# 16-head attention: packed q and k masked per head, transposes gathered into one PSUM bank

## The diff under test

The weights of q and k are loaded packed, and one pair of matmuls per batch entry projects all heads into `pz`. ScalarE copies both to SBUF (`raw`). For each quad ScalarE and VectorE make q and k from it: `own` has, for every partition, a one in the column of the quad that owns it, and serves as a scale by partition, with a shift by partition beside it. A quad is now heads s, 4 + s, 8 + s and 12 + s. `px` now holds only transposes: the maxima of a quad in its first half and the weighed rows of the quad three before in its second; VectorE reads both and releases the bank once. `peak` has four buffers instead of two. The diff, cut to its core:

```diff
@@ -120,14 +120,21 @@
...
-            pool.memset(h.wq[:, :, :], 0.0).then_inc(clear, 1)
-            pool.memset(h.wk[:, :, :], 0.0).then_inc(clear, 1)
-            pool.memset(h.bq[:, :], 0.0).then_inc(clear, 1)
-            pool.memset(h.bk[:, :], 1.0).then_inc(clear, 1)
             pool.memset(h.v[:, :, :, :, :], 1.0).then_inc(clear, 1)
             pool.memset(h.peak[:, :, :, :, :], 0.0).then_inc(clear, 1)
-            pool.wait_ge(clear, 6)
-            pool.wait_ge(cut, 5)
+            pool.memset(h.eighth[:, :, :], 1.0).then_inc(clear, 1)
...
+            pool.affine_select(out=h.eighth[:, :, :], in_=h.eighth[:, :, :], compare_op=ALU.is_ge, fill=0.0,
+                               base=0, pattern=[[-32, 4], [-8, 4]], channel_multiplier=1).then_inc(cut, 1)
...
+            pool.tensor_tensor(h.own[:, :], h.eighth[:, 0, :], h.eighth[:, 1, :], ALU.add).then_inc(cut, 1)
...
-        self.wq = mem.sb("l0a_wq", [P, heads, row])
-        self.wk = mem.sb("l0a_wk", [P, heads, row])
+        self.wq = mem.sb("l0a_wq", [P, D])
+        self.wk = mem.sb("l0a_wk", [P, D])
         self.wv = mem.sb("l0a_wv", [P, D])
         self.wo = mem.sb("l0a_wo", [P, D])
-        self.bq = mem.sb("l0a_bq", [P, quads])
-        self.bk = mem.sb("l0a_bk", [P, quads])
+        self.bq = mem.sb("l0a_bq", [P, 1])
+        self.bk = mem.sb("l0a_bk", [P, 1])
...
+        self.eighth = mem.sb("l0a_eighth", [P, 4, 4])
+        self.own = mem.sb("l0a_own", [P, 4])
         self.v = mem.sb("l0a_v", [P, 2, 2, heads, row])
-        self.peak = mem.sb("l0a_peak", [P, 2, 2, 4, row])
+        self.peak = mem.sb("l0a_peak", [P, 4, 2, 4, row])
...
+    BEHIND = 3
+    STEPS = 8 * BATCH + 12
...
         found = []
-        if m % 2 == 1:
-            if 0 <= (m - 7) // 2 < ALL:
-                found.append(("pv", (m - 7) // 2))
-            if 0 <= (m - 3) // 2 < ALL:
-                found.append(("turn", (m - 3) // 2))
+        if m % 2 == 0:
+            if 0 <= (m - 8) // 2 < ALL:
+                found.append(("pv", (m - 8) // 2))
         else:
-            if 0 <= (m - 8) // 2 < ALL:
-                found.append(("back", (m - 8) // 2))
-            if m // 2 + 2 < ALL:
-                found.append(("qk", m // 2 + 2))
+            if 0 <= (m - 3) // 2 < ALL or 0 <= (m - 9) // 2 < ALL:
+                found.append(("turns", (m - 3) // 2))
             b = m // 8
-            if m % 8 == 4 and b < BATCH:
+            if m % 8 == 7 and b + 2 < BATCH:
+                found.append(("qk", b + 2))
+            if m % 8 == 5 and b < BATCH:
                 found.append(("v", b))
-            if m % 8 == 0 and 0 <= b - 2 < BATCH:
+            if m % 8 == 1 and 0 <= b - 2 < BATCH:
                 found.append(("flip", b - 2))
-            if m % 8 == 2 and 0 <= b - 2 < BATCH:
+            if m % 8 == 3 and 0 <= b - 2 < BATCH:
                 found.append(("out", b - 2))
         return found
 
+    def mask_at(m):
+
+        return (m + 3) // 2 if m % 2 == 1 and 2 <= (m + 3) // 2 < ALL else None
...
+    x_turn = {n: i for i, n in enumerate(n for what, n in order if what == "turns")}
+    z_turn = {j: n for n, j in enumerate(j for j in order if j[0] != "turns")}
...
+        raw = mem.sb("l0a_raw", [P, 2, 2, SEQ])
...
-                        pe.wait_ge(px_free, x_turn["qk", m // 2] + 1)
+                        pe.wait_ge(q_saved, m // 2 + 1)
+                        pe.wait_ge(k_saved, m // 2 + 1)
...
-                def qk(n):
-                    if x_turn["qk", n]:
-                        pe.wait_ge(px_free, x_turn["qk", n])
-                    b, s = n // QUADS, n % QUADS
+                def qk(b):
+                    if z_turn["qk", b]:
+                        pe.wait_ge(pz_free, z_turn["qk", b])
                     x = st.xnt[:, b * SEQ:(b + 1) * SEQ]
-                    pe.matmul(px[:, 0, :], wq[:, 4 * s:4 * s + 4, :], x, start=True, stop=True)
-                    pe.matmul(px[:, 1, :], wk[:, 4 * s:4 * s + 4, :], x, start=True, stop=True).then_inc(px_ready, 1)
-
-                def turn(n):
-
-                    pe.wait_ge(px_free, x_turn["turn", n])
-                    pe.wait_ge(max_ready, 2 * n + 2)
-                    for t in range(2):
-                        ins = pe.transpose(px[:, 0, t * P:(t + 1) * P], peak[:, n % 2, t, :, :].rearrange("p g c -> p (g c)"),
-                                           c.ident[:, :])
+                    pe.matmul(pz[:, 0, :], wq[:, :], x, start=True, stop=True)
+                    pe.matmul(pz[:, 1, :], wk[:, :], x, start=True, stop=True).then_inc(pz_ready, 1)
+
+                def turns(n):
+
+                    if x_turn[n]:
+                        pe.wait_ge(px_free, x_turn[n])
+                    if n < ALL:
+                        pe.wait_ge(max_ready, 2 * n + 2)
+                        for t in range(2):
+                            ins = pe.transpose(px[:, 0, t * P:(t + 1) * P], peak[:, n % 4, t, :, :].rearrange("p g c -> p (g c)"),
+                                               c.ident[:, :])
+                    if n >= BEHIND:
+                        pe.wait_ge(pz_free, z_turn["pv", n - BEHIND] + 1)
+                        for t in range(2):
+                            ins = pe.transpose(px[:, 1, t * P:(t + 1) * P], z[:, (n - BEHIND) % 2, t * P:(t + 1) * P], c.ident[:, :])
                     ins.then_inc(px_ready, 1)
...
-                def back(n):
-                    pe.wait_ge(pz_free, z_turn["back", n])
-                    for t in range(2):
-                        ins = pe.transpose(pz[:, 0, t * P:(t + 1) * P], z[:, n % 2, t * P:(t + 1) * P], c.ident[:, :])
...
+                    pe.wait_ge(px_free, x_turn[QUADS * b + QUADS - 1 + BEHIND] + 1)
...
-                def save_q(n):
-                    act.wait_ge(px_ready, x_turn["qk", n] + 1)
+                def save_raw(b):
+                    act.wait_ge(pz_ready, z_turn["qk", b] + 1)
+                    if b >= 2:
+                        act.wait_ge(k_saved, QUADS * (b - 1))
+                    act.activation(raw[:, b % 2, :, :], pz[:, :, :], ACT.Copy).then_inc(pz_free, 1)
+
+                def mask_q(n):
+                    act.wait_ge(shift_set, 3)
+                    act.wait_ge(pz_free, z_turn["qk", n // QUADS] + 1)
                     if n >= 2 * QUADS:
                         act.wait_ge(turned_scores_ready, 2 * (n - 2 * QUADS) + 2)
                     s = n % QUADS
-                    act.activation(q[:, (n // QUADS) % 2, s, :], px[:, 0, :], ACT.Identity, bias=bq[:, s:s + 1]).then_inc(q_saved, 1)
+                    act.activation(q[:, (n // QUADS) % 2, s, :], raw[:, (n // QUADS) % 2, 0, :], ACT.Identity, bias=shift_q[:, s:s + 1],
+                                   scale=own[:, s:s + 1]).then_inc(q_saved, 1)
...
+                    if mask_at(m) is not None:
+                        mask_q(mask_at(m))
...
-                def save_k(n):
-
-                    dve.wait_ge(q_saved, n + 1)
+                def set_shifts():
+
+                    dve.tensor_scalar(shift_q[:, :], own[:, :], bq[:, 0:1], None, ALU.mult).then_inc(shift_set, 1)
+                    dve.tensor_scalar(shift_k[:, :], own[:, :], bk[:, 0:1], 1.0, ALU.mult, ALU.add).then_inc(shift_set, 1)
+                    dve.wait_ge(shift_set, 2)
+                    dve.tensor_tensor(shift_k[:, :], shift_k[:, :], own[:, :], ALU.subtract).then_inc(shift_set, 1)
+                    dve.wait_ge(shift_set, 3)
+
+                def mask_k(n):
+
+                    dve.wait_ge(pz_free, z_turn["qk", n // QUADS] + 1)
                     if n >= 2 * QUADS:
                         dve.wait_ge(turned_scores_ready, 2 * (n - 2 * QUADS) + 2)
                     s = n % QUADS
-                    dve.tensor_scalar(k[:, (n // QUADS) % 2, s, :], px[:, 1, :], bk[:, s:s + 1], None, ALU.add).then_inc(px_free, 1)
+                    dve.tensor_scalar(k[:, (n // QUADS) % 2, s, :], raw[:, (n // QUADS) % 2, 1, :], own[:, s:s + 1], shift_k[:, s:s + 1],
+                                      ALU.mult, ALU.add).then_inc(k_saved, 1)
 
                 def highest(m):
 
                     n = m // 2
                     dve.wait_ge(scores_ready, m + 1)
-                    if n >= 2:
-                        dve.wait_ge(px_ready, x_turn["turn", n - 2] + 1)
-                    to = peak[:, n % 2, :, 2 * (m % 2):2 * (m % 2) + 2, HD].rearrange("p t g -> p g t")
+                    if n >= 4:
+                        dve.wait_ge(px_ready, x_turn[n - 4] + 1)
+                    to = peak[:, n % 4, :, 2 * (m % 2):2 * (m % 2) + 2, HD * ((n + 1) % 4)].rearrange("p t g -> p g t")
                     dve.tensor_reduce(to, ps[m % 2][:, :, :, :], AX.X, ALU.max, negate=True).then_inc(max_ready, 1)
 
                 def add_peak(n):
 
-                    dve.wait_ge(px_ready, x_turn["turn", n] + 1)
                     mine = q[:, (n // QUADS) % 2, n % QUADS, :]
-                    dve.tensor_tensor(mine, mine, px[:, 0, :], ALU.add).then_inc(px_free, 1)
```

(163 more changed lines are left out.)

## The program it belongs to

```python
# 16 sequences of 256 tokens, width 128, 16 heads of 8 channels; src is the layer's normalized input
q = (src @ Wq + bq).reshape(B, T, 16, 8)
k = (src @ Wk + bk).reshape(B, T, 16, 8)
v = (src @ Wv + bv).reshape(B, T, 16, 8)
scores = einsum('bqhd,bkhd->bhqk', q, k) * 8 ** -0.5
probs = softmax(scores, axis=-1)
out = einsum('bhqk,bkhd->bqhd', probs, v).reshape(B, T, 128) @ Wo + bo
```

## Baseline

| quantity | value |
|---|---|
| time, median of 3 runs | 2263.21 us (2262.9 to 2271.84) |
| the profiled execution's own time | 2263.8 us |
| its span | 2262.0 us |
| mean granted TensorE clock | 0.921 |
| TensorE matmul busy over the span | 2022.2 us (89%) |
| 250 to 411 us of the attention: TensorE, VectorE, ScalarE, GpSimd busy | 160.79, 117.55, 97.31, 42.77 us of 161 |
| granted TensorE clock there | 1.00 |

### Its profile

How to read it: one execution, slowest core, us unless ns; L and a number is a source line. 1 busy time by engine, 2 the same in 40 slices (tenths; PEclk the granted TensorE clock), 3 DMA queues, 4 the chain that set the end, 5 groups by cost and what they waited for, 6 DMA issues and landing times. The chain is left out here.

```text
span 2262.0 us, 47075 instructions
## 1 busy us (share of the span) xinstructions
PE 2022.2 (89%) x18407; PEld 1391.1 (61%) x18407; DVE 1403.7 (62%) x3541; ACT 1063.5 (47%) x2552; POOL 660.1 (29%) x736
## 2 busy tenths in 40 slices
PE   4769999988879999698868898959999999999998
PEld 2546666657766677454546555755666666666565
DVE  4657777743555555456536886148767776777577
ACT  4436556542244454322234437346666666666222
POOL 4237920002110000103753006743333333333000
PEclk8769999998999999899985559979999999999999
DMA  1052030002010000241251004330000000000000
GB/s 48 19 43 15 2 39 2 2 17 57 13 56 1 1 1 1 66 145 21 39 141 38 2 22 132 41 103 7 1 1 1 2 1 1 1 1 1 6 15 19
DMA packets 118330, 63.65 MB, mean 28 GB/s; under 512 B 66232, under 2 KB 113632, under 8 KB 116960
## 3 DMA queue, kind: packets, MB, share of 16 engines
q1 hardware_dynamic: 106128, 51.85, 9.5%
q0 software_dynamic: 11264, 8.66, 2.7%
q10 hardware_dynamic: 720, 0.14, 0.0%
HBM read 36.76 MB, written 23.86 MB: 27 GB/s over the span
## 5 line engine op out<-in xcount | busy, mean ns | idle before, releaser
L3104 ACT ACTIVATE l_prob<-l_ps,l_neg_max 128x128 f32<-128x128 f32 (+1 forms) x512 | 208.6, 420 | 47.4 <-DVE l_neg_max L3203 42.5
L1684 ACT ACTIVATE l0a_prob<-l0a_pst 128x1024 f32<-128x1024 f32 x128 | 131.2, 1025 | 119.7 <-PE l0a_pst L1602 119.7
L2989 POOL TENSOR_TENSOR l_prob<-l_prob,l_total 128x256 f32<-128x256 f32 x128 | 78.5, 613 | 365.0 <-DVE l_total L3211 365.0
L1735 DVE TENSOR_REDUCE l0a_peak<-l0a_ps 128x4 f32<-128x1024 f32 x128 | 156.2, 1221 | 16.0 <-PE l0a_ps L1597 13.9
L1597 PE MATMUL l0a_ps<-l0a_k,l0a_q 32*128 32x256 f32 x1024 | 146.5, 406 | 3.0 <-ACT l0a_prob L1684 2.5
L680 ACT ACTIVATE l0e_hidden<-l0e_ph,l0f_b 128x512 f32<-128x512 f32 x128 | 87.8, 687 | 129.2 <-PE l0e_ph L591 129.2
L3199 DVE TENSOR_TENSOR l_ps<-l_ps,future 128x512 f32<-128x512 f32 x128 | 89.4, 698 | 93.3 <-PE l_ps L3035 93.1
L1602 PE MATMUL l0a_pst<-l0a_q,l0a_k 32*128 32x256 f32 x1024 | 145.8, 400 | 0.2 <-ACT l0a_prob L1684 0.2
L601 PEld LDWEIGHTS l0e_py<-l0f_w,l0e_hidden 128*128 128x128 f32 x1024 | 119.7, 192 | 35.0 <-ACT l0e_hidden L680 32.6
L2990 POOL TENSOR_TENSOR l_prob<-l_prob,l_total 128x512 f32<-128x512 f32 x128 | 133.2, 1040 | 0.0
L601 PE MATMUL l0e_py<-l0f_w,l0e_hidden 128*128 128x128 f32 x1024 | 129.8, 280 | 0.3 <-ACT l0e_hidden L680 0.3
(11 more groups left out here) (538 smaller groups left out, 4998.9 us busy)
## 6 DMA issues: line engine op xcount, KB each, us to landing
l_band<-zero SPq DMA_DIRECT2D x16, 272.0 KB, 6.7
x_tok<-in_x_dram SPq DMA_DIRECT2D x2, 2048.0 KB, 8.1
l2f_w<-in_L_ffn_w_dram SPq DMA_DIRECT2D x2, 2048.0 KB, 9.9
l_rows<-l_band SPq DMA_DIRECT2D x16, 256.0 KB, 3.7
l1f_w<-in_L_ffn_W_dram SPq DMA_DIRECT2D x3, 1024.0 KB, 12.2
gd_tri<-gp_tri SPq DMA_DIRECT2D x8, 256.0 KB, 2.0
l0f_w<-gd_tri SPq DMA_DIRECT2D x8, 256.0 KB, 10.6
gd_tri<-l0f_w SPq DMA_DIRECT2D x8, 256.0 KB, 8.1
```

Of the source, the lines that this page charges most:

```text
L1684: act.activation(prob[:, (n // 2) % 2, pair, :, :].rearrange("p g t s -> p g (t s)"), pst[:, :, :, :].rearrange("p g t s -> p g (t s)"), A ...
L1735: dve.tensor_reduce(to, ps[m % 2][:, :, :, :], AX.X, ALU.max, negate=True).then_inc(max_ready, 1)
L3104: act.activation(prob[:, m % 4, h, cols], ps[m % 2][:, h, cols], ACT.Exp, bias=neg_max[:, m % 4, h, t:t + 1], accum_out=total[:, m % 4, h, ...
```

## Measured

Faster: a run takes 0.53% less time than it did.

| | before | after |
|---|---|---|
| time, median of 9 runs (us) | 2265.85 (2262.65 to 2273.51) | 2253.82 (2248.99 to 2261.45) |
| ratio to before | | 0.9947, 95% interval 0.9928 to 0.9966 |
| span of the profiled execution (us) | 2262.0 | 2249.6 |
| attention stage (us) | 344.9 | 337.0 |
| recurrence behind it (us) | 143.9 | 138.2 |

The kernel became about 12 us faster. The stage is counted from GpSimd's first addition of the output bias to the end of VectorE's last addition of the output; the recurrence from there to the start of VectorE's copy out of `gr_po`, one of its last four outputs.

What follows compares the result with a forecast made beforehand. Before, TensorE looked like the limit in the attention; after, the loop of scores, exp and release through one buffer. 12.5 us from 16 batch entries and 2 us at the start, summed as 14 us, gave 2249 us, between 2239 and 2260.

Steps and rivals of the forecast that it cites:

- the steady pace of the attention: 16-head attention: seven steps at 2.40 us and the projecting one at 2.55, an entry 19.35 where 20.13; 12.5 us for 16.
- The start of the stage: Start of the attention, where projections alternated with scores: may give 2 us more.
- The limit after the change: Attention steps: one buffer of transposed scores makes the next wait for the exp; block of scores, exp, release, about 2.39 us.
- 36 us of projections: TensorE's projections of q and k, 0.76 us saved in three quads of four: about 36 us if TensorE alone set the pace.
- why the steps with another job shrink: Attention steps with a job for the values, flip or output shrink from 2.76 towards 2.40 us; the others hardly gain.
- The way to the other side: First half: GpSimd's SBUF work holds up k's masking, maxima some 0.7 us late in each of 28 quads; time near 2268 us.

## Review

### Why the prediction was right, and where it was not

**Outcome and main cause.** 2249 us was predicted, 2253.82 measured, 12 us less than before. The main cause is the steady pace of the attention: eight steps, one batch entry, take 19.32 us instead of 20.22. Over the 12 entries between the 25th and the 121st exp this gave 11.0 us, the largest gain in the profile. Predicted were 12.5 us for 16 entries, from 20.13 us an entry before, and steps of 2.40 us and one of 2.55 after; measured were 2.40 and 2.53. The start of the stage, to which the prediction gave 2 us, gave 2.8 up to the first exp.

Step by step: the two steps with the output and the values went from 2.75 to 2.40 us, the one with the flip from 2.53 to 2.40, and the four with the weighed rows, from which the transposes of the maxima moved away, from 2.45 to 2.40; the one that now projects went from 2.40 to 2.53.

**The limit after the change: right.** The prediction held that 36 us of projections would not be won, because transposed scores go through one buffer and the next wait for the exp. (The 36 us count two matmuls of 0.38 us for a quad; the trace has four, which overlap and hold TensorE for some 0.86 us, so 48 pairs are about 41 us. The forecast didn't use the term.) With exps over half of the columns the changed kernel's steps fell to between 1.97 and 2.12 us and the stage got 27.5 us shorter; the kernel before, with the same edit, only 2.4 us. The change moved the limit to that loop, from TensorE's list and, right behind it, the chain of uses of the bank `pz`.

**The step that failed: why the steps with another job shrink.** The prediction put it down to TensorE's time for the projections. The runs show that this time is only one of two conditions:

| an entry of 8 steps, us | projections in every quad | few or narrow projections |
|---|---|---|
| banks and order of jobs as before | 20.22 | 20.06 |
| banks, order of jobs and maskings as after | 20.98 | 19.32 |

With the projections narrowed to 8 columns and nothing else changed, an entry of the old kernel gained 0.16 us: the values and the output waited 0.21 us for VectorE to normalize the transposed rows out of the bank that they were to fill, and their steps stayed at 2.71 us. With the projections' time put back into the steps with transposes, the changed kernel lost 1.66 us an entry, and its step with the values took 3.02 us. Neither part paid alone: the new sharing takes the normalizing out of the way of the values and the output, but puts two more transposes into their step, and only with the projections gone does that step's own work, 2.11 us with half exps, fit under the 2.40 us of the loop.

**The way to the other side: right in kind, wrong in place.** It was that GpSimd's work holds up the masking of k, now SBUF to SBUF, by 0.7 us in 28 quads. Holds of up to 2.53 us did occur in many quads between 216 and 300 us, and the exps behind them stayed within 0.05 us of their pace, so they cost next to nothing. But GpSimd's two products of 8.87 us held two maskings for 5.5 us each, and the exps there fell back by 7.3 us: TensorE stood still for 5.0 us of them, and its granted clock was 0.57 for a while after the first hold. With the products cut into pieces the maskings took 0.46 and 0.50 us, the clock stayed at 1.00 there and the stage took 5.5 us less. The old kernel wrote k from PSUM: its maskings took 0.47 us beside the same products. The Trainium skill describes such holds ("SBUF — State Buffer", Who interferes with whom): a tensor_scalar between SBUF operands can take the pair of ports that VectorE shares with GpSimd, and whoever starts first keeps it for the whole instruction. The trace agrees: the first hold ended at 195.11 us, the product at 194.95. The Trainium skill also says ("VectorE: DVE Perf Modes", Why PSUM operands drop a tier) that an operand in PSUM rules that mode out; no masking from PSUM was held here.

**What was not foreseen, and helped.** 5.6 us of the 12.4 between the two profiled executions lie behind the attention, practically all of them in the recurrence, which the change doesn't touch. Windows over it with the granted clock (the figure after the engines' busy times), first before, then after:

```profile
498.40:514.00 15.60, 10.71 (x208) 9.09 (x208) 2.62 (x5) 2.17 (x4) 5.57 (x6) 0.56 0.63 182
514.00:517.00 3.00, 1.65 (x32) 1.34 (x29) 0.95 (x2) 1.08 (x2) 0.60 (x1) 1.00 0.43 70
517.00:528.00 11.00, 10.21 (x199) 9.59 (x196) 5.49 (x9) 0.00 (x0) 0.00 (x0) 0.53 0.09 15
```

```profile
491.60:508.00 16.40, 11.49 (x208) 9.91 (x208) 2.64 (x5) 2.17 (x4) 5.49 (x6) 0.50 0.62 175
508.00:617.00 109.00, 90.91 (x3260) 80.12 (x3252) 54.34 (x93) 26.92 (x49) 19.22 (x19) 1.00 0.11 19
```

Before, the clock rose at 514 us, fell again at 517 and stayed at its lower level to 528; after, it rose at 508 and held to 617. Over all eight profiles this stretch took 143.9, 141.8, 142.2 and 145.2 us with the old sharing and 138.2, 139.7, 141.3 and 151.1 us with the new, and its length goes with its mean granted clock: 0.90 at 138.2 us, 0.87 at 143.9 and 0.84 at 151.1, the last in the changed kernel with the projections put back. So these 5.6 us are not shown to be the change's doing; whether they recur in its other runs stays open. They and the 7.3 us of the held maskings, neither of which is in the predicted sum, happen to nearly cancel: that the predicted total is so near the measured one is in part luck.

### What to carry to other kernels

An engine that is never idle may still not be what a saved instruction buys time from: list, for each step, the work and the chain of bank uses side by side, since the longer of the two sets the step, and both must shrink. Ask where the next loop lies (here scores, exp and release through one buffer, 2.40 us) before counting saved time. Work moved from PSUM to SBUF on VectorE is to be looked at beside GpSimd's longest instruction, not its average one.

### What the runs showed of the hardware

- A VectorE tensor_scalar of 128x256 from SBUF to SBUF took 0.40 us alone, and 5.53, 5.56 and 8.80 us beside a GpSimd product of 8.9 us; a GpSimd memset of 3.57 us held it for 3.49 us. VectorE's work with an operand in PSUM was not held in the same stretches: the additions to q took at most 0.42 us, the maxima at most 1.23.
- A masking by ScalarE from SBUF with scale and bias by partition took 0.59 us, where writing q from PSUM with a bias took 0.47.
- In the kernels with fewer or narrower projections the full clock was granted later in the stage: 1.00 from 166 us on before, but 0.51 over 160 to 174 us and 1.00 from there after, and 0.50 until 180 us with narrow projections in the old kernel. Where the first of the two maskings was held, TensorE stood still for 3.40 us, up to 195.21, and the clock, 1.00 until 194 us, was 0.57 over 194 to 202.
